# Linear attention of one decoder block: norms and their order of work

## The diff under test

The loop over passes becomes an unrolled list of slots; in slot g each engine works on several groups at different phases (the projections and norms of g+2, the turned inputs of g+3, the attention of g, the dense product of g-1, the output norm of g-2, the residual norm of g-3). The projection weights are centred once, so that products have no mean; ScalarE squares them with a running sum, GpSimd turns the sums into scales by a power of -0.5, and ScalarE applies them. GpSimd scales and shifts keys as well as values. The mask goes into v once, squared (`em2`), and into the column of ones. The statistics of the output and residual norms stay on VectorE; their power is on GpSimd and their applying on ScalarE. The copies of x and ctx are gone. One bank (`one_bank`) serves the turned q and the dense product.

```diff
-                    for n, (k, parts) in enumerate(((2, S2), (1, S2), (0, P))):
-                        if n:
-                            seq.wait()
-                            dve.wait_ge(var_ready, i * 10 + (3 * p + n))
-                        ln_stats(dve, seq, projected[p][k], stats[p][0:parts], mv[k][p][0:parts], var_ready)
...
+            def scale_of(k, g):
+                parts = KINDS[k][0]
+                ss, sc = squares[k][g % 2][0:parts], scales[k][g % 2][0:parts]
+                pool.wait_ge(squares_ready, 3 * g + k + 1)
+                steps.done(pool.tensor_scalar(sc, ss, 1.0 / D, 1e-6, ALU.mult, ALU.add))
+                steps.wait()
+                pool.tensor_tensor(sc, sc, half[0:parts], ALU.pow).then_inc(scales_ready, 1)
...
+            def values(g):
+                v = vx[g % 2][:, :, 0:D]
+                pool.wait_ge(v_normed, g + 1)
+                pool.tensor_copy(vx[g % 2][:, :, D], w["em"][:, g * GB:(g + 1) * GB])
+                steps.done(pool.tensor_tensor(v, v, over_seqs(gamma_row[0:S2, :]), ALU.mult))
+                steps.wait()
+                steps.done(pool.tensor_tensor(v, v, over_seqs(beta_row[0:S2, :]), ALU.add))
+                steps.wait()
+                pool.tensor_tensor(v, v, over_last(em2[:, g * GB:(g + 1) * GB], D), ALU.mult).then_inc(v_ready, 1)
+
+            def keys(g):
+                k = kn[g % 2][:]
+                pool.wait_ge(k_normed, g + 1)
+                steps.done(pool.tensor_tensor(k, k, over_seqs(gamma_row[0:S2, :]), ALU.mult))
+                steps.wait()
+                pool.tensor_tensor(k, k, over_seqs(beta_row[0:S2, :]), ALU.add).then_inc(k_scaled, 1)
+
+            def shift_of(p, epsilon, ready):
+                steps.done(pool.tensor_scalar(rstd[p][:], mv[p][:, :, 1], epsilon, None, ALU.add))
+                steps.wait()
+                steps.done(pool.tensor_tensor(rstd[p][:], rstd[p][:], half[:], ALU.pow))
+                steps.wait()
+                steps.done(pool.tensor_tensor(shift[p][:], mv[p][:, :, 0], rstd[p][:], ALU.mult))
+                steps.wait()
+                pool.tensor_scalar(shift[p][:], shift[p][:], -1.0, None, ALU.mult).then_inc(ready, 1)
...
+            for g in SLOTS:
+                if live(g - 3):
+                    residual(g - 3)
+                if live(g + 2):
+                    for k in range(3):
+                        scale_of(k, g + 2)
+                if live(g - 2):
+                    pool.wait_ge(out_var, g - 1)
+                    if g >= 3:
+                        pool.wait_ge(out_normed, g - 2)
+                    shift_of(0, 1e-6, out_shift)
+                if live(g + 2):
+                    values(g + 2)
+                    keys(g + 2)
+                if live(g - 3):
+                    pool.wait_ge(res_var, g - 2)
+                    if g >= 4:
+                        pool.wait_ge(x_ready, g - 3)
+                    shift_of(1, LN_EPS, res_shift)
...
+            def square(k, g):
+                parts, src = KINDS[k]
+                act.wait_ge(product_ready, 3 * g + k + 1)
+                if g >= 2:
+                    act.wait_ge(scales_ready, 3 * (g - 1))
+                for s in range(GB):
+                    last = act.activation(junk[0:parts, k, s, :], src[0:parts, s * D:(s + 1) * D], ACT.Square, accum_out=squares[k][g % 2][0:parts, s:s + 1])
+                last.then_inc(squares_ready, 1)
...
+            def apply(k, g):
+                parts, src = KINDS[k]
+                dst, ready = ((vx, v_normed), (kn, k_normed), (qn, q_normed))[k]
+                act.wait_ge(scales_ready, 3 * g + k + 1)
+                if g >= 2:
+                    if k == 2:
+                        act.wait_ge(q_turned, g - 1)
+                    else:
+                        act.wait_ge(kv_ready, g - 1)
+                for s in range(GB):
+                    last = act.activation(dst[g % 2][:, s, 0:D], src[0:parts, s * D:(s + 1) * D], ACT.Copy, scale=scales[k][g % 2][0:parts, s:s + 1])
+                last.then_inc(ready, 1)
...
+            for g in SLOTS:
+                if live(g):
+                    relu(g)
+                if live(g + 2):
+                    square(0, g + 2)
+                    square(1, g + 2)
+                    apply(0, g + 2)
+                if live(g + 3):
+                    turned_out(g + 3)
+                if live(g + 2):
+                    square(2, g + 2)
+                    apply(1, g + 2)
+                    apply(2, g + 2)
+                if live(g - 2):
+                    act.wait_ge(out_shift, g - 1)
+                    for s in range(GB):
+                        last = act.activation(res[(g - 2) % 3][:, s, :], res[(g - 2) % 3][:, s, :], ACT.Identity, bias=shift[0][:, s:s + 1], scale=rstd[0][:, s:s + 1])
+                    last.then_inc(out_normed, 1)
+                if live(g - 3):
+                    act.wait_ge(res_shift, g - 2)
+                    for s in range(GB):
+                        last = act.activation(X[:, (g - 3) * GB + s, :], res[(g - 3) % 3][:, s, :], ACT.Identity, bias=shift[1][:, s:s + 1], scale=rstd[1][:, s:s + 1])
+                    last.then_inc(x_ready, 1)
...
+            def project(g):
+                pe.wait_ge(turned_ready, g + 1)
+                for k, normed in enumerate((v_normed, k_normed, q_normed)):
+                    if g:
+                        pe.wait_ge(normed, g)
+                    parts, dst = KINDS[k]
                     for s in range(GB):
+                        moved = cT[g % 2][:, s * S2:(s + 1) * S2] if k < 2 else xT[g % 2][:, s * T:(s + 1) * T]
+                        last = pe.matmul(dst[0:parts, s * D:(s + 1) * D], moved, centred[:, k, :], start=True, stop=True)
+                    last.then_inc(product_ready, 1)
...
+            def turn_q(g):
+                pe.wait_ge(q_normed, g + 1)
+                if g >= 2:
+                    pe.wait_ge(biased_ready, g - 1)
+                for s in range(GB):
+                    last = pe.transpose(one_bank[:, s * T:(s + 1) * T], qn[g % 2][:, s, :], ident[:])
+                last.then_inc(q_turned, 1)
+
+            def key_values(g):
+                pe.wait_ge(k_ready, g + 1)
+                pe.wait_ge(v_ready, g + 1)
+                if g:
+                    pe.wait_ge(att_ready, g)
+                for s in range(GB):
+                    last = pe.matmul(kv_bank(s), kn[g % 2][:, s, :], vx[g % 2][:, s, :], start=True, stop=True)
+                last.then_inc(kv_ready, 1)
...
+            def dense(g, part):
+                pe.wait_ge(spread_ready, 2 * g + part + 1)
+                if part == 0:
+                    pe.wait_ge(qr_ready, min(g + 2, GROUPS))
+                    if g:
+                        pe.wait_ge(biased_ready, g)
+                for s in range(2):
+                    at = 2 * part + s
+                    for e in range(DEPTH0):
+                        last = pe.matmul(one_bank[:, at * D:(at + 1) * D], spread[(2 * g + part) % 4][:, s, e, :], w["dense_w"][:, e * D:(e + 1) * D],
+                                         start=(e == 0), stop=(e == DEPTH0 - 1))
+                last.then_inc(dense_ready, 1)
...
+            for g in SLOTS:
+                if live(g):
+                    key_values(g)
+                    turn_q(g)
+                if live(g + 2):
+                    project(g + 2)
+                if live(g + 3):
+                    turn_xc(g + 3)
+                if live(g - 1):
+                    dense(g - 1, 0)
+                if live(g):
+                    numerators(g)
+                if live(g - 1):
+                    dense(g - 1, 1)
...
+            for g in SLOTS:
+                if live(g - 2):
+                    dve.wait_ge(dense_ready, 2 * (g - 1))
+                    if g >= 5:
+                        dve.wait_ge(x_ready, g - 4)
+                    dve.tensor_tensor(res[(g - 2) % 3][:], by_seq(one_bank[:]), over_seqs(w["dense_b"][:]), ALU.add).then_inc(biased_ready, 1)
+                    dve.wait_ge(biased_ready, g - 1)
+                    if g >= 3:
+                        dve.wait_ge(out_shift, g - 2)
+                    stats_of(0, res[(g - 2) % 3], out_var)
+                if live(g):
+                    masked(g)
+                    dve.wait_ge(qr_ready, g + 1)
+                    dve.tensor_scalar(qT[g % 2][:], qT[g % 2][:], 1e-6, None, ALU.add).then_inc(qp_ready, 1)
+                if live(g + 1):
+                    dve.wait_ge(k_scaled, g + 2)
+                    dve.tensor_scalar(kn[(g + 1) % 2][:], kn[(g + 1) % 2][:], 0.0, 1e-6, ALU.max, ALU.add).then_inc(k_ready, 1)
+                if live(g - 3):
+                    dve.wait_ge(res_ready, g - 2)
+                    if g >= 4:
+                        dve.wait_ge(res_shift, g - 3)
+                    stats_of(1, res[(g - 3) % 3], res_var)
+                if live(g):
+                    attend(g)
```

(173 more changed lines are left out.)

117 lines of the change are left out of this document (removed).

## The computation

```python
def _layernorm(x, g, b):
    m = jnp.mean(x, axis=-1, keepdims=True)
    var = jnp.var(x, axis=-1, keepdims=True)
    return (x - m) * jax.lax.rsqrt(var + EPS_LN) * g + b
...
qh = _split_heads(_layernorm(q @ wq, ln_gamma, ln_beta))
kh = _split_heads(_layernorm(k @ wk, ln_gamma, ln_beta))
vh = _split_heads(_layernorm(v @ wv, ln_gamma, ln_beta))
q_prime = jax.nn.relu(qh) + EPS_K
k_prime = (jax.nn.relu(kh) + EPS_K) * em
vh = vh * em
kv = jnp.einsum('bhnd,bhne->bhde', k_prime, vh)
z = 1.0 / (jnp.einsum('bhnd,bhd->bhn', q_prime, k_prime.sum(axis=-2)) + EPS_K)
att = jnp.einsum('bhnd,bhde,bhn->bhne', q_prime, kv, z)
out = att.reshape(bsz, -1, D_MODEL) @ dense_w + dense_b
return _layernorm(out, ln_gamma, ln_beta)
...
x = _layernorm(x + that, axis=-1)
```

## Where the time went without the edit

| | us |
|---|---|
| median of three runs | 1807.43 |
| the profiled execution, its own time | 1810.34 |
| its span in the trace | 1808.6 |
| the linear attention, first copy to last written X | 287.7 |
| VectorE busy in it | 209.00 |
| TensorE busy in it | 145.22 |
| GpSimd busy in it | 75.92 |
| ScalarE busy in it | 26.27 |

### Profiler output for the unedited kernel

The page is one execution under the profiler, slowest core; times in us unless marked ns, Lnnn a source line. Parts: engine busy times, 40 slices in busy tenths (PEclk is TensorE's granted clock), DMA queues, the critical chain, the costliest instruction groups (busy, mean ns, idle before and its releaser), DMA issues. The chain is left out here.

```text
span 1808.6 us, 23504 instructions
## 1 busy us (share of the span) xinstructions
PE 1285.7 (71%) x7642; PEld 997.1 (55%) x7643; DVE 1106.1 (61%) x2510; ACT 751.6 (42%) x1276; POOL 647.2 (36%) x556
## 2 busy tenths in 40 slices
PE   3435536545609933776767999999999799889897
PEld 1224536445506621543555777777777676667675
DVE  3655876777303335666662566566665489898976
ACT  4453010010102213455444666666666455545454
POOL 0000241222260043000003555566556436556575
PEclk9667667677559976667766999999999889999999
DMA  8200000000211113000000000000000023334231
GB/s 206 77 0 0 1 0 0 0 0 0 59 63 39 38 46 94 0 0 0 0 0 1 1 2 1 1 1 1 1 1 1 1 85 111 105 96 131 90 125 63
DMA packets 70240, 65.33 MB, mean 36 GB/s; under 512 B 16480, under 2 KB 49162, under 8 KB 70026
## 3 DMA queue, kind: packets, MB, share of 16 engines
q1 hardware_dynamic: 60810, 57.02, 10.9%
q0 software_dynamic: 2048, 4.20, 0.8%
q10 hardware_dynamic: 7296, 3.02, 0.7%
HBM read 54.38 MB, written 9.83 MB: 36 GB/s over the span
## 5 line engine op out<-in xcount | busy, mean ns | idle before, releaser
L1721 POOL TENSOR_TENSOR t_hidden_part<-t_hidden,t_hidden_part 128x512 fp32r<-128x512 f32 x136 | 188.9, 1397 | 133.8 <-ACT t_hidden_part L1771 133.7
L2020 DVE TENSOR_TENSOR t_hidden<-t_hidden,t_combine 128x512 f32<-128x512 f32 x128 | 161.6, 1263 | 4.1
L1771 ACT ACTIVATE t_hidden_part<-t_hidden 128x512 fp32r<-128x512 f32 x136 | 85.7, 630 | 92.2 <-DVE t_hidden L2020 92.1
L2013 DVE TENSOR_TENSOR t_hidden<-t_act_gate,t_bank 128x512 f32<-128x512 f32 x136 | 92.2, 678 | 40.1 <-ACT t_act_gate L1791 23.2
L1841 PE MATMUL t_bank<-t_xT_high,t_wT_high 128*128 128x512 f32 x272 | 110.9, 408 | 5.4 <-DVE t_hidden L2013 5.0
L1841 PE MATMUL t_bank<-t_xT_low,t_wT_high 128*128 128x512 f32 x272 | 107.9, 397 | 0.0
L1841 PE MATMUL t_bank<-t_xT_high,t_wT_low 128*128 128x512 f32 x272 | 107.6, 395 | 0.0
L1791 ACT ACTIVATE t_act_gate<-t_bank 128x512 f32<-128x512 f32 x136 | 80.3, 590 | 51.4 <-PE t_bank L1841 51.2
L1841 PE MATMUL t_bank<-t_hidden_part,t_wT_high 128*128 128x512 f32 x272 | 89.2, 410 | 13.0 <-POOL t_hidden_part L1721 12.3
L1285 POOL TENSOR_TENSOR L_xattn_Wkv<-L_xattn_Wkv,sa_rsum 128x960 f32<-128x960 f32 x32 | 57.3, 1791 | 75.3 <-DVE sa_rsum L1558 75.3
L530 PE MATMUL la_bank<-L_xattn_dense_w,la_spread 128*128 128x128 f32 x512 | 67.4, 301 | 17.7 <-DVE la_spread L601 17.7
(11 more groups left out here) (406 smaller groups left out, 3508.0 us busy)
## 6 DMA issues: line engine op xcount, KB each, us to landing
t_combine<-weights_of SPq DMA_DIRECT2D x256, 128.0 KB, 2.9
sorted_x<-t_zeros SPq DMA_DIRECT2D x1, 2496.0 KB, 10.3
X<-in_x SPq DMA_DIRECT2D x4, 512.0 KB, 7.7
L_ffn_fc<-in_L_ffn_expert_fc SPq DMA_DIRECT2D x1, 2048.0 KB
L_ffn_proj<-in_L_ffn_expert_proj SPq DMA_DIRECT2D x1, 2048.0 KB
out<-X SPq DMA_DIRECT2D x8, 256.0 KB, 2.3
ctx<-in_ctx SPq DMA_DIRECT2D x1, 1920.0 KB, 16.2
t_x_in<-sorted_x SPq DMA_DIRECT2D x3, 448.0 KB, 3.8
```

Source lines behind the costliest of these rows:

```text
L1721: pool.tensor_tensor(parts[1][u % 4][:], hidden[u % 3][:], parts[0][u % 4][:], ALU.subtract).then_inc(hidden_ready, 1)
L1771: act.activation(parts[0][u % 4][:], hidden[u % 3][:], ACT.Copy).then_inc(high_ready, 1)
L2013: dve.tensor_tensor(hidden[u % 3][:], act_gate[u % 2][:], up_bank[u % 2][:], ALU.mult).then_inc(product_ready, 1)
L2020: dve.tensor_tensor(hidden[u % 3][:], hidden[u % 3][:], combine[n % AHEAD1][:], ALU.mult).then_inc(weighed, 1)
```

## On the chip

Change in run time: -4.6%.

The changed kernel takes 1724.31 us (median of four runs, 1721.42 to 1724.94) against 1807.81 us for the kernel before on the same chip: a ratio of 0.954, 95% interval 0.953 to 0.955, or 83.5 us less. The profiled execution's span went from 1808.6 to 1719.7 us; these two executions took 1810.34 and 1721.42 us and so lie further apart than the medians.

The account below looks back on a forecast made before the run. With groups overlapped, GpSimd's 19 us plus waiting was taken to bound full slots at 22 us; fill, slots and drain made about 211 us instead of 287.7, 76 us less, giving 1731 us, between 1700 and 1764.

Parts of the forecast that it names:

- That no engine was the limit before: Linear attention stage of 287.7 us before the change: no engine limits throughout, VectorE busy 209.0 us, engines wait for each other.
- VectorE's remainder: Spreading, two remaining statistics, masking and division kept on VectorE: 12 to 13 us a group, against 26 before.
- GpSimd's 19 us a group: GpSimd's large operations, five powers and some ten small ones: about 19 us a group, bounding a full slot.
- the ten small operations: Some ten small GpSimd operations a group, counted without their own time within GpSimd's about 19 us.
- ScalarE's 16 us a group: 32 ScalarE calls of 0.31 to 0.48 us, twelve with 0.19 us accumulator reads, some 2 us of copies: about 16 us.
- TensorE's 18 us a group: TensorE keeps its work, 18 us a group; slots without a residual run at its 16 to 18 us.
- Full slots of 22 us: Three slots with groups fully overlapped: GpSimd's 19 us plus its wait for the squares of q, 22 us each.
- The wait for the squares of q: GpSimd's wait in a full slot for squares that follow the applied v: 2 to 4 us more.
- Fill and early slots: Start of the linear attention stage: fill 30 us, then three slots without a residual at 17 us each.
- The last slots and the drain: End of the stage: two slots at 18 us, then a drain of 28 us with the last group alone.
- The way in which it could have ended slower: Engines one after the other in every slot: 53 us a slot, 424 us for eight groups, 1944 us; slower 0.03.

## Looking back

### Why the prediction came near, and where its terms were off

The main cause of the 83.5 us is the overlap of groups: with the slots of the change and the old division of work the kernel took 1746.3 us, 61.2 less than before, while the new division in the old, paired order took 1829.1, 21.6 more than before. Neither run is quite pure: the first also lacks the copies and the keys' mask of before (6.7 us of VectorE's time), and in the second two groups share banks that each had for itself. The new division of work is worth another 22.0 us once groups overlap, because then the busiest engine counts: with the old division VectorE was busy 53.2 of 55.3 us in two slots of 27.7 us, and after the change GpSimd is the busiest, 151.1 of 203.9 us.

- That no engine was the limit before, and that waits between phases were the cost: right. TensorE's wait ahead of the projections went from 38.2 to 4.3 us, GpSimd's ahead of the residual from 132.1 to 0.0. The run with the new division in the old order took VectorE from 209 to 94 us of work and gained nothing.
- VectorE's remainder, put at 12 to 13 us a group: 99.2 / 8 = 12.4 us. Without overlap the same work took 93.7 / 8 = 11.7, so 0.7 us of it is slowing beside GpSimd, in the spreading and the keys' maximum, which the forecast did not have.
- GpSimd's 19 us a group as the bound: its busy time was 151.1 / 8 = 18.9 us, and 20.6 us of work added to it, for which nobody waits, lengthened the kernel by 17.7. But the agreement is in part luck: two errors cancel. Without overlap the same work took 136.0 / 8 = 17.0 us, as the ten small operations took 2.2 us a group, where the forecast of 19 leaves them at least 3.7 behind its large operations and powers. The other 15 us of the stage, 1.9 a group, are stretching: 13.8 of them fall on operations that ran while VectorE spread, and the forecast had no term for that.
- ScalarE's 16 us a group: 91.4 / 8 = 11.4 us. The forecast added up durations, but calls in a row overlap: four of 0.48 us into X take 1.65 us together, and the 0.19 us accumulator read that it added to each square overlaps the next square, so that one square follows another every 0.25 us. GpSimd was busier, and no run shows a price of this error.
- TensorE's 18 us a group as the pace of slots without a residual, put at 17 us: wrong in size and in the engine. From one relu to the next the first three slots took 14.0, 14.7 and 16.5 us, 45.1 in all where 51 were forecast. GpSimd was busier in them than TensorE, 37.1 us against 34.6, and work added to GpSimd lengthened this part of the stage too. TensorE itself needed 9.2, 11.7 and 13.7 us of them: the first slot has no dense product yet (54 matmuls, against 102 and 118 in the next two), and the 18 us were the busy time at a mean granted clock of 0.70, while in the other two slots the clock was 1.00, that is 2.4 GHz throughout, and 0.96.
- Full slots of 22 us, three of them: near. From one residual to the next on GpSimd they took 21.7, 23.7 and 23.1 us, 68.5 where 66 were forecast. The wait for the squares of q, put at 2 to 4 us, was 1.9, 1.9 and 0.9; the term that is missing is the stretching of GpSimd's operations, 8.4 us in these three. (By ScalarE's relus the same slots are 28.0, 23.7 and 23.1 us; the first takes in 4.7 us before GpSimd begins its first full round.)
- Fill and early slots, 30 and 51 us: 77.6 up to GpSimd's first residual. The last slots and the drain, 64 us: 57.9. In the drain GpSimd waits 18.4 us for VectorE's statistics, and ScalarE's order makes this longer: with the relu moved ahead of the applying into X these waits fell to 11.3 us, and the time by 6.9, of which 3.7 came out in the drain and 2.9 in the full slots.
- In sum 203.9 us against 211 forecast; the errors were of both signs, and the time came 6.7 us below the forecast of 1731. That it came so near is in part luck.

The way in which it could have ended slower, engines one after the other in each slot, did not come: full slots were 22 to 24 us and not 53. Where groups do not overlap, the new division of work comes some way towards it: 309.9 us for eight groups, taken two at a time, 38.7 each.

How operations on GpSimd stretch is seen in this piece of the timeline after the change (start, duration, both in us):

```profile
276.96 4.63 DVE L677 TENSOR_TENSOR la_spread<-la_att,la_own_run 128x1024 f32<-128x1024 f32 x4
277.41 0.84 POOL L443 TENSOR_TENSOR la_shift<-la_mv,la_rstd 128x4 f32<-128x4 f32 x1
278.33 1.07 POOL L445 TENSOR_SCALAR la_shift<-la_shift 128x4 f32<-128x4 f32 x1
...
279.36 1.15 POOL L424 COPY la_vx<-L_xattn_em 120x4 f32<-120x4 f32 x1
...
280.47 2.17 POOL L425 TENSOR_TENSOR la_vx<-la_vx,L_xattn_gamma_row 120x512 f32<-120x512 f32 x1
```

While VectorE spreads, with two operands from SBUF, three operations on 4 columns take 0.84 to 1.15 us each, and the scaling of v takes 2.17. One slot later, at 300.1 us and just ahead of the spreading, the two shift operations took 0.20 and 0.23; in the kernel before the scaling of v took 1.18. Quarters of the spreading's 4.63 us end at 278.1, 279.3 and 280.4 us, and the three small operations end 0.1 us behind them, at 278.25, 279.40 and 280.51, as if each waited for a spreading operation to end; their starts lie as far apart, 0.9 to 1.1 us. The Trainium skill (SBUF — State Buffer, "Who interferes with whom") says that a VectorE instruction with two SBUF inputs contends with a GpSimd instruction that reads SBUF. By that rule, the trace agrees, with 151.1 us of GpSimd busy time here against 136.0 for the same operations with the new division in the old order, where the spreading kept its 1.22 us.

### What to carry to other kernels

Here waits between phases went by overlapping groups, not by lightening the busiest engine: the division of work over more engines added handovers, and paid only when other groups filled them. Once groups overlap, balance by the busiest engine and price its operations beside the engine that it collides with. To learn whether an engine sets the pace, add work there that nobody waits for: here 86% of what was added to GpSimd came out in the time, all of it in the full slots and three quarters ahead of them, which no count of busy shares says as plainly. And look where a wait stands before it is given a part in the pace: GpSimd's longest was in the drain alone.

### What was not expected of the hardware

- The accumulator read behind a square on ScalarE, 0.19 to 0.27 us, overlaps the next square: in a row, squares of 128 columns start every 0.25 us.
- Spreading beside GpSimd's work slows one or both: four spreading operations took 4.63 us in most slots and 7.44 us in one where GpSimd was scaling v and k all the while, each of whose operations then took 1.90 to 2.26 us.
- The keys' maximum on VectorE, with one tensor operand, took 0.43 to 0.45 us in four slots and 1.48 to 1.49 us in the four where it met the residual on GpSimd.
